# x is kept on chip from the start, the offset branch leaves the grouped convolution, and the gather is cut in two

## What was changed

- x (X1) is loaded first, by chunks of 128 channels, and stays on chip; the loads of strips of x ahead of the projection are gone. Group statistics are taken from it in three ranges of groups instead of nine batches.
- The offset slot leaves the grouped convolution (slots 10 to 9, 120 to 108 columns). The offset convolution is now 13 tap passes over x for each chunk: chunks 0 and 1 on VectorE, chunk 2 multiplied on ScalarE and added on GpSimd. Mean, scale and borders are corrected afterwards.
- Layer norm, GELU, dots, tanh and indices of the offsets are placed inside the loop over groups (groups 18 to 28).
- Values go to two tensors in device memory, channels 0 to 255 and 256 to 383. Each is stored and gathered by itself, with 14 indirect DMAs each; the first two strips of the projection are split the same way.
- Convolution input is loaded two groups at a time in 4 slots (before: four in 3), the laid weights have 6 slots of two groups (before: all 32 groups), AQ has 4 slots instead of 5; fc2's weights are loaded after the projection instead of under it, qw's and projw's after the convolution.

```diff
-VS_, KO, QS = 4, 2, 4
+VS_, KO, QS = 4, 1, 4
-GB = 4
-BATCH = ((0, 1), (1, 4)) + tuple((g, g + GB) for g in range(GB, GROUPS, GB))
+GB = 2
+NB = GROUPS // GB
+DSLOTS = 6
+GRANGE = ((0, 10), (10, 21), (21, 32))
-XSLOTS = 3
-AQ_SLOTS = 5
+XSLOTS = 4
+AQ_SLOTS = 4
-VCH = ((0, 11), (11, 22), (22, 32))
+VCUT = (0, 256, C)
+VDONE = (22, GROUPS)
+TAPS = ((0, 0, 1),) + tuple((a, f, kx) for a in range(2) for f in range(2) for kx in range(3) if (a, f, kx) != (0, 0, 1))
...
 # SyncE
+            load_rows(0, 0, L // 2, "x_ld0")
+            load_rows(0, L // 2, L, f"x_ld{KC}")
             load_x(0)
...
             load_x(1)
+            load_rows(1, 0, L, "x_ld1")
             load_x(2)
+            load_rows(2, 0, L, "x_ld2")
+            load_x(3)
...
             for g in range(GROUPS):
                 store_queries(g)
...
+                if 0 <= g - VDONE[0] - 2 < SR:
+                    for a in range(2):
+                        store_values(0, g - VDONE[0] - 2, a)
+            for r in range(SR):
+                for a in range(2):
+                    store_values(1, r, a)
+            sp.wait_ge(s["cv"], 2 * GROUPS)
             sp.dma_start(woT[:, :, :], d["w_outT"]).then_inc(s["wo_ld"], 16)
...
-            for t in range(STRIPS):
-                sp.dma_start(X1[:, :, strip_px(t)], xin_v[:, :, strip_px(t)]).then_inc(s[f"x1_ld{t}"], 16)
...
 # GpSimd
+            def add_tap(i):
+                x, y, w = tap_views(KC - 1, i)
+                pool.wait_ge(s["tapm"], i)
+                after(pool, "tap2", i)
+                pool.tensor_tensor(y, y, tap_product(i), ALU.add).then_inc(s["tap2"], 1)
...
-            pool.wait_ge(s["pair_st"], PAIR_ALL)
...
+            for i in range(NV):
+                pool.wait_ge(s[f"pair_st{i}"], PAIR_ALL)
+                pool.wait_ge(s["ixi"], 1)
                 alone(pool)
+                for t in range(KT):
+                    for r in range(2):
+                        pool.indirect_dma_start(
+                            out=GV[i][:, t, r, :], out_offset=None,
+                            in_=near_d[i], in_offset=bass.IndirectOffsetOnAxis(ap=IX[:, i, r, t:t + 1], axis=1),
+                        ).then_inc(s[f"gath{t}"], 16)
+                for t in range(KT):
+                    pool.wait_ge(s[f"gath{t}"], (i + 1) * 32)
+                    alone(pool)
...
 # TensorE
             for g in range(GROUPS):
                 convolve(g)
                 for done in turned_behind(g):
                     turn(done)
...
+                elif g == 19:
+                    for t in range(0, 3):
+                        turn_offsets(t)
+                elif g == 20:
+                    for t in range(3, 6):
+                        turn_offsets(t)
+                elif g == 21:
+                    turn_offsets(6)
+                elif g == 23:
+                    offsets_back(0, 0)
+                    offsets_back(0, 1)
+                elif g == 24:
+                    offsets_back(0, 2)
+                    offsets_back(1, 0)
+                elif g == 25:
+                    offsets_back(1, 1)
+                    offsets_back(1, 2)
+                    offset_dots(0)
+                elif g == 26:
+                    offset_dots(1)
...
+            for t in range(KT):
+                key_value(0, t)
+            key_value_out(0)
+            for t in range(2):
+                project_part(t, range(0, 2))
+            for t in range(KT):
+                key_value(1, t)
+            key_value_out(1)
+            for t in range(2):
+                project_part(t, range(2, KC))
+            for t in range(2, STRIPS):
+                project_strip(t)
...
 # VectorE
+            def offset_taps(i):
+                for k in range(2):
+                    x, y, w = tap_views(k, i)
+                    after(dve, f"tap{k}", i)
+                    if i == 0:
+                        ts_(y, x, w, None, ALU.mult).then_inc(s[f"tap{k}"], 1)
+                    else:
+                        stt(y, x, w, y, ALU.mult, ALU.add).then_inc(s[f"tap{k}"], 1)
...
 # VectorE, in its loop over groups
+                if g in (5, 8):
+                    x_fold(g // 3)
+                if g == 1:
+                    x_stats(1, 0, STRIPS // 2)
...
+                elif g == 18:
+                    offset_borders()
+                elif g in (20, 21):
+                    for t in range(3 * (g - 20), 3 * (g - 20) + 3):
+                        offset_stats(t)
+                elif g == 22:
+                    offset_stats(6)
+                    offset_moments()
+                elif g == 23:
+                    offset_norm()
+                elif g == 27:
+                    offsets_in()
+                elif g == 28:
+                    sample_points()
+                if 6 <= g < 6 + NTAP:
+                    offset_taps(g - 6)
```

More of the change, by code:

```diff
@@ L114, in scratch @@
         return nc.dram_tensor(name, shape, F32, kind="Internal").ap()
-    pair_d = scratch("pair_scr", (L, C))
-    near_d = pair_d.rearrange("(o l) c -> o (l c)", o=1)
+    pair_d = [scratch(f"pair_scr{i}", (L, VCUT[i + 1] - VCUT[i])) for i in range(NV)]
+    near_d = [p.rearrange("(o l) c -> o (l c)", o=1) for p in pair_d]
     v1_d = scratch("v1_scr", (L, C))
@@ L203, in build @@
[L203 to L216, removed]
@@ L217, in build @@
-        at = [w2t_at + KC * NK * 4]
-        assert VB_ * 2 * C <= KC * NK and at[0] >= w2t_at + 2 * KC * C * 4
+        assert at[0] <= back_end, (at[0], back_end)
+        at = [rest_at]
+        VW = [sb(f"VW{i}", [TK, KT, VS_, VCUT[i + 1] - VCUT[i]], at=at) for i in range(NV)]
+        KK = sb("KK", [TK, KT, C], at=at)
+        otm_at = at[0]
+        OTM, TP = sb("OTM", [TK, KT, C], at=list(at)), sb("TP", [P, 2, NK], at=list(at))
+        at[0] += KT * C * 4
+        AQ += [sb("AQ", [MO, QUARTER], at=at) for i in range(2)]
@@ L292, in build @@
         names += [f"gath{t}" for t in range(KT)] + [f"q_st{i}" for i in range(AQ_SLOTS)]
-        names += [f"x1_ld{t}" for t in range(STRIPS)]
+        names += [f"pair_st{i}" for i in range(NV)] + [f"xs_ld{i}" for i in range(XSLOTS)]
+        names += [f"x_ld{k}" for k in range(KC + 1)]
         s = {n: sem("s_" + n) for n in names}
@@ L352, in strip_px, with stat_step @@
             return slice(t * T, (t + 1) * T)
-        FRONT_CONSTS, FOLD_CONSTS, CONSTS = 5, 2, 10
+        FRONT_CONSTS, FOLD_CONSTS, CONSTS = 7, 5, 9
         NSTEP = 11
[L356 to L359, removed]
+        MEAN_STEP, VAR_STEP, EPS_STEP = 2, 7, 8
+        W2_BANK = 3
+        BACK = (5, 6)
+        PAIR_ALL = SR * 2 * 16
+        PB = ((0, 1, 2), (4, 5, 6))
+        def stat_step(g):
+            return next(j for j, (lo, hi) in enumerate(GRANGE) if lo <= g < hi)
         def q_rows(g):
@@ L397, in store_queries, with store_values @@
                                  AQ[g % AQ_SLOTS][r:r + (hi - lo) * QS, :]).then_inc(s[f"q_st{g % AQ_SLOTS}"], 16)
[L399 to L406, removed]
+            def store_values(i, r, a):
+                sp.wait_ge(s["vko_ev"], VDONE[i])
+                sp.dma_start(pair_v[i][a, r], VW[i][r * WK:(r + 1) * WK, :, 2 * a:2 * a + 2, :].rearrange("w t b c -> w t (b c)")
+                             ).then_inc(s[f"pair_st{i}"], 16)
             for g in range(GROUPS):
                 store_queries(g)
-                b = BATCH_OF[g]
-                if g == BATCH[b][1] - 1 and b + XSLOTS < NB:
+                if g % GB == GB - 1 and g // GB + XSLOTS < NB:
                     sp.wait_ge(s["cv"], 2 * g + 2)
[L413 to L420, removed]
+                    load_x(g // GB + XSLOTS)
+                if 0 <= g - VDONE[0] - 2 < SR:
[5 more added lines that the diff above has]
+            sp.wait_ge(s["cv"], 2 * GROUPS)
+            alone(sp)
             sp.dma_start(woT[:, :, :], d["w_outT"]).then_inc(s["wo_ld"], 16)
+            sp.dma_start(head0[:, :], d["head0"]).then_inc(s["head0_ld"], 16)
+            sp.dma_start(grp[:, :, :], d["grp"]).then_inc(s["grp_ld"], 16)
             sp.wait_ge(s["turned"], GROUPS)
+            sp.wait_ge(s["dots"], len(GT))
+            alone(sp)
             for i in range(AQ_SLOTS):
@@ L488, in _ @@
             pool.wait_ge(s["front_ld"], FRONT_CONSTS * 16)
             lay_weights(0)
-            for b, (lo, hi) in enumerate(BATCH):
-                pool.wait_ge(s["gn_step"], b * NSTEP + VAR_AT)
-                pool.tensor_tensor(scale0[:, lo:hi], xvar[:, 0:hi - lo], nhalf[0:MO, 0:hi - lo], ALU.pow).then_inc(s["gn0_rstd"], 1)
-                if b + 1 < NB:
-                    lay_weights(b + 1)
+            lay_weights(1)
+            group_root(0)
+            for b in range(2, DSLOTS):
+                lay_weights(b)
@@ L496, in _ @@
+            group_root(1)
+            for i in range(1, NTAP):
+                add_tap(i)
+                if i == 2:
+                    group_root(2)
+                if i % 2:
+                    lay_weights(DSLOTS + i // 2)
```

(180 more changed lines are left out.)

660 lines of the change are left out of this document (342 added, 318 removed).

## What the kernel has to compute

```python
x = x + L0(_gn(x), ...)            # _gn: 32 groups of 12 channels
# L0, x now normalised:
value = dwconv3x3(x, w_v, b_v, 1)              # 56 x 56
query = dwconv3x3(x, w_q, b_q, 1)              # 56 x 56
key   = dwconv3x3(x, w_k, b_k, 2)              # 28 x 28
off   = dwconv3x3(x, w_off1, b_off1, 2)        # 28 x 28
o = gelu(layernorm_over_channels(off) * ln_g + ln_b)
offset = einsum('bhwc,pc->bhwp', o, w_off2)    # 2 numbers a point
pos = tanh(offset + ref)
v_sampled = grid_sample_bilinear(value, pos)   # 784 points
attn = einsum('bcm,bcn->bmn', query, key) * SCALE
out = einsum('bmn,bcn->bcm', attn, v_sampled)
y = einsum('bchw,oc->bohw', out, w_out)
```

## The kernel as it stood

| what | value |
|---|---|
| time, median of 3 runs | 578.94 us (575.53 to 579.87) |
| the profiled execution's own time | 576.12 us |
| its span on the slowest core, core 1 | 574.3 us |
| spans of the eight cores | 566.5 to 574.3 us |
| mean granted TensorE clock, by core | 0.932 to 0.949 |
| TensorE busy | 520.3 us (91%) |
| VectorE busy | 306.7 us (53%) |
| ScalarE busy | 232.9 us (41%) |
| GpSimd busy | 167.9 us (29%) |
| DMA | 46.16 MB, mean 80 GB/s |

### One profiled run, no edit

How to read it: one execution, slowest core, us unless ns; L and a number is a source line. 1 busy time by engine, 2 the same in 40 slices (tenths; PEclk the granted TensorE clock), 3 DMA queues, 4 the chain that set the end, 5 groups by cost and what they waited for, 6 DMA issues and landing times.

```text
span 574.3 us, 7498 instructions; the slowest of 8 cores (566.5 to 574.3 us)
## 1 busy us (share of the span) xinstructions
PE 520.3 (91%) x2873; PEld 463.6 (81%) x2873; DVE 306.7 (53%) x658; ACT 232.9 (41%) x395; POOL 167.9 (29%) x90
## 2 busy tenths in 40 slices
PE   4698999997627998699999999999999999999996
PEld 2354665654517998699999999999999999999996
DVE  3846798864434577225544545645833483247113
ACT  1122433433514230177666555444434443543431
POOL 0322122200074453034554643333320332033000
PEclk9576999999655999699999999999999999999999
DMA  8835688755676951311100030010011001100101
GB/s 201 169 67 125 126 171 193 154 104 121 170 207 163 312 237 35 131 43 42 41 1 1 0 92 1 1 42 2 1 42 44 1 1 42 43 1 1 43 2 42
DMA packets 26346, 46.16 MB, mean 80 GB/s; under 512 B 6958, under 2 KB 21894, under 8 KB 25286
## 3 DMA queue, kind: packets, MB, share of 16 engines
q1 hardware_dynamic: 24575, 40.70, 27.4%
q0 software_dynamic: 1120, 4.82, 3.3%
q10 hardware_dynamic: 615, 0.15, 0.2%
HBM read 31.16 MB, written 9.68 MB: 71 GB/s over the span
## 4 chain that ended last, share of the span: by engine, by line
PE 75%; DVE 17%; POOL 3%; DMA 3%; issue 2%; ACT 0%; SPq 0%; DVEq 0%; ACTq 0%; POOLq 0%
PE bank L573 12%; PE bank L575 12%; PE bank L574 12%; PE bank L599 8%; PE bank L732 5%; PE bank L733 5%; PE bank L734 5%; DVE xbst L1253 4%; PE bank L752 4%; PE bank L850 2%; DVE VKO L1305 2%; PE bank L658 2%; DMA XS<-in_xs 2%; PE bank L837 1%; DVE xnm L1297 1%
## 5 line engine op out<-in xcount | busy, mean ns | idle before, releaser
L599 PE MATMUL bank<-XS,DW 96*120 96x392 f32 x256 | 104.0, 560 | 0.8 <-DVE XS L1286 0.7
L599 PEld LDWEIGHTS bank<-XS,DW 96*120 96x120 f32 x256 | 50.9, 208 | 38.3 <-issue 12.5
L1009 ACT ACTIVATE AQ<-bank,bias,scale 120x392 f32<-120x392 f32 x64 | 43.1, 678 | 91.1 <-PE bank L599 69.0
L1160 ACT ACTIVATE S<-bank,b 128x392 f32<-128x392 f32 x48 | 28.1, 585 | 82.3 <-PE bank L575 82.3
L530 POOL TENSOR_TENSOR rk<-kn,nhalf 128x16 f32<-128x16 f32 (+3 forms) x16 | 46.0, 2887 | 52.7 <-DVE kn L1497 52.7
L1615 DVE TENSOR_TENSOR SL<-S,SH 128x392 fp32r<-128x392 f32 x48 | 26.8, 562 | 57.4 <-ACT SH L1163 57.4
L732 PE MATMUL bank<-WKVH,XH 128*128 128x384 f32 (+1 forms) x150 | 51.7, 345 | 3.7 <-DVE XL L1491 3.7
L573 PE MATMUL bank<-SH,W2H 128*128 128x392 f32 x144 | 50.9, 353 | 0.7 <-DVE SL L1615 0.7
L733 PE MATMUL bank<-WKVL,XH 128*128 128x384 f32 (+1 forms) x150 | 50.7, 338 | 0.0
L734 PE MATMUL bank<-WKVH,XL 128*128 128x384 f32 (+1 forms) x150 | 50.7, 338 | 0.0
L573 PE MATMUL bank<-XRH,W1H 128*128 128x392 f32 x144 | 49.3, 342 | 0.0
(11 more groups left out here) (181 smaller groups left out, 1142.2 us busy)
## 6 DMA issues: line engine op xcount, KB each, us to landing
XS<-in_xs SPq DMA_DIRECT2D x7, 1218.0 KB, 8.9
X<-in_xt SPq DMA_DIRECT2D x8, 588.0 KB, 13.1
QF<-AQ SPq DMA_DIRECT2D x30, 147.0 KB
pair_scr<-VKO SPq DMA_DIRECT2D x32, 101.1 KB
V<-v_scr SPq DMA_DIRECT2D x4, 588.0 KB
fc2w<-in_fc_w SPq DMA_DIRECT2D x1, 2304.0 KB, 16.6
fc1w<-in_fc_w SPq DMA_DIRECT2D x1, 2304.0 KB, 8.6
out<-X SPq DMA_DIRECT2D x3, 588.0 KB, 3.1
```

Source lines behind the costliest of these rows:

```text
L599: last = mm(bank[(2 * g + h) % 3][0:MO, 0:CT].rearrange("p (r w) -> p r w", w=WK), DW[:, 2 * g + dx, :], xs[:, h * HALF:(h + 1) * HALF, dx ...
L1009: fn(AQ[g % AQ_SLOTS][:, h * CT:(h + 1) * CT], bank[(2 * g + h) % 3][0:MO, 0:CT], ACT.Identity, bias=bias0[:, g:g + 1], scale=scale0[:, g: ...
L1160: fn(S[:, j % 2, :], bank[j % 2][:, 0:T], ACT.Silu, bias=b1[:, j:j + 1]).then_inc(s["s_s"], 1)
```

## Expected

TensorE was taken to bound the convolution, VectorE close behind. Convolution to 151 us, last values and joint matrix to about 179, projection to 214 instead of 227, later stages unchanged: 13 us less, 566 us, range 554 to 579.

## Measured

Run time went up by 11.5%.

The changed kernel takes 643.3 us (median, 641.7 to 646.9) against 577.4 us (575.5 to 579.9) measured beside it: 1.115 times as long, 95% interval 1.108 to 1.122. A gain of 13 us was forecast; it is a loss of 66 us.

The account below looks back on a forecast made before the run.

Parts of the forecast that it names:

- a loop 10 us longer: Convolution loop: offset work on TensorE (about 6 us) and waits (5 us) make it end near 151 us instead of 140.9.
- the gain behind the loop: From the loop's end near 151 us: joint matrix formed at about 179, projection done at 214 instead of 227.
- The first step that failed: Inside the convolution loop: turning offsets and forming dots, about 6 us of TensorE in program order, plus 5 us of waits.
- its unlikely case: In-order offset work stalls TensorE and drops its clock; loop ends near 158 us, kernel takes 582; chance of slower 0.11.
- That comes out even: VectorE in the loop: loses 31.7 us of statistics on XS, gets 12 us of statistics on x and 21 of taps.
- GpSimd's adds hide beneath the loop: Convolution loop: GpSimd's twelve adds cost about 1.9 us each and hide beneath the loop.
- the first part would be gathered by then: Behind the loop: two thirds of gather and sampling can run before or under the wait for the last third.
- TensorE bounds the convolution: Kernel before, 60 to 90 us: TensorE busy 29.88 of 30 us, so it bounds the convolution, VectorE close behind at 26.60.
- the second layer keeps its length: Behind the first 227 us: the later stages keep their length.
- the remaining projection: After the joint matrix at about 179 us: 6.7 strips of 5.2 us take 35 us, ending at 214.

## Looking back

### Why the prediction was wrong

The prediction had the kernel 13 us faster, at 566 us: a loop 10 us longer, and 23 us gained behind it. It took 643.3 us. The main cause is the loop over groups. From group 8 to group 31 it took 131.3 us instead of 76.2, because the finishing of the offsets was put inside it (35.6 us of the 55) and because the tap passes over x run on VectorE while GpSimd adds (19.5 us). The start lost another 16.3 us, and the gain behind the loop did not come.

- **The first step that failed: the finishing of the offsets inside the loop, in program order.** The prediction gave the turning of the offsets and their dots 6 us of TensorE and 5 us of waits. Those instructions took 14.6 us of TensorE, the waits before them 13 us, and groups 19 to 31 grew by 35.6 us, from 39.9 to 75.5. With the finishing moved back behind the loop alone, they took 35.9 us at a granted clock of 1.00, and the kernel 630.0 us. With TensorE running the same transposes and dots in the loop but on data that had long been there, they took 49.1 us. So of the 39.6 us that the placement costs the loop, 13.2 are the instructions with what they do to the clock. The other 26.4 are the waits for ScalarE and VectorE, the lower clock behind them, and whatever the finishing's own work on those two engines delays. The prediction had a drop of the clock only in its unlikely case, and there the loop ended at 158 us; it ended at 205. What came back behind the loop was 22.8 us, so that the placement costs 13 us in the total.
- **"That comes out even" for VectorE was the second step that failed.** It compared sums of busy time and had GpSimd's adds hide beneath the loop. VectorE had been busy 26.60 of 30 us (60 to 90 us of the kernel before), so any stretching showed. Taps over 784 elements were given 0.8 us; they took 1.69 in the mean beside GpSimd's adds and 1.02 with the adds left out. The padding that the next convolution waits for was stretched with them. Groups 8 to 19 grew by 19.5 us. With twelve of the thirteen taps left out on all engines they took 36.0 us, as before, and the kernel 621.7 us; with only GpSimd's adds left out 41.5, and the kernel 628.7 us. So the adds cost 14.3 us of this stretch and the rest of the tap passes 5.5.
- The Trainium skill's page "SBUF — State Buffer", section "Who interferes with whom", says that a VectorE instruction with two SBUF inputs contends with a GpSimd instruction that reads SBUF, and that the one issued second blocks. The traces here agree with the first: two-input tap passes took 1686 ns with the adds and 1022 without, copies out of PSUM 497 and 500 ns. Which one blocks was not tested; two paddings on VectorE ended within 0.1 us of the add beside them.
- **The start was taken as unchanged, and it moved 16.3 us.** The prediction had no term for it. The first eviction waited until 34.2 us for small constants (0.8 to 64 KB each) that ScalarE's queue had issued by 6.7 us, while about 7 MB of x and XS stood on the other queue. With the second and third chunk of x held until these constants were in, the eviction came at 23.9 us and the kernel took 633.2 us.
- **The gain behind the loop was mis-sized.** From the end of the loop to the joint matrix 28 us were forecast: 8 to 10 for storing the last third of the values, 17 for gathering and sampling it, 3 for the matrix. Measured on the slowest core were 52.5 (204.7 to 257.2 us): 12.9 until VectorE's last copies were done, for which there was no term and which stood 10.7 us for something that the profile does not name; 11.2 for storing; 25.8 for gathering and sampling; 2.6 for the matrix. The 14 issues alone took 17 us, and 17.8 in the kernel before, where 14 were forecast. On the seven other cores the copies were done 0.7 to 2.7 us behind the last turning, and the step that failed is that the first part would be gathered by then: its gather began 5 us after its indices were ready and 4 to 5 us ahead of the last turning, its 14 issues took 17 us, its data landed another 8 to 10 us later, and only then did the second part's 14 issues begin, 19 to 22 us behind the copies. The tail of the finishing did leave this stretch (putting it back costs 22.8 us there), yet the stretch is 2.6 us longer than before. Part of what was freed went into waits that the tail had covered: with the finishing put back, the second part's first issue came 4.3 to 4.8 us after the first part's last one, and here 9 to 11 us on seven cores and 17 on the slowest. With one gather instead of two it was 4 us longer still, so the split is not what took the gain; that the totals differ is not shown.
- Right were: TensorE bounds the convolution in the kernel before, the second layer keeps its length (335.7 against 336.6 us), and the remaining projection takes 36 us (257.2 to 293.1) where 35 were forecast.

Three parts were undone one at a time. The finishing back behind the loop is worth 13 us of the 66, no adds on GpSimd 15, the constants ahead 10; all the tap passes but one, adds included, are worth 22. What all of them together would give was not run. The lower clock of the start, VectorE's stand on the slowest core and the late data of the first gathers stay without a cause that is shown.

### What to carry to other kernels

Before work is moved into a loop bound by TensorE, go through each place where TensorE would wait in program order: here waits of 0.6 to 3.9 us were followed by matmuls at about half the speed. More slack for the producers of such work is the thing to try; no run here did. Do not add busy times of VectorE and GpSimd as if they were independent, when both read their operands from SBUF; look at which small instruction on VectorE the next matmul waits for. And when large loads move to the start, ask for each small constant behind which packets it will queue.

### What the runs showed of the hardware

- Small loads on one queue are held up by large ones on another. ScalarE's queue moved 1208 packets, 0.19 MB, and the last landed 27 us after its issue. In the kernel before it had 615 packets and its largest constant, 64 KB, landed after 14.6 us. While both queues had work they moved nearly the same number of packets: 939 for 0.12 MB and 943 for 5.12 MB from 8 to 28 us, and in the kernel before 521 and 518 from 4 to 12 us. The Trainium skill's page "DMA: Bandwidth & Descriptors", section "Queues, rings and completion order", has each engine go round its queue rows one packet at a time; the two traces agree with that.
- TensorE's granted clock fell from 1.00 to 0.50 (1.2 GHz) with PE busy 8.00 of 8 us, behind 24 matmuls of two columns each. A busy share of 100% in the profile does not say that the clock stays. That these matmuls were the reason is argued from the order of events on all eight cores, not shown by a run without them.
- An indirect DMA costs GpSimd 1.2 us from issue to issue, whether it brings 2 KB or 1 KB per row: 14 issues took 17 us for the part of 256 channels (196.2 to 213.0) and for the part of 128 (228.9 to 246.0).
